# A graph network's edge loop: tiles of 127 edges in groups of 508 in place of 128 in groups of 512

**Profile.** How to read it: one execution, slowest core, us unless ns; L and a number is a source line. 1 busy time by engine, 2 the same in 40 slices (tenths; PEclk the granted TensorE clock), 3 DMA queues, 4 the chain that set the end, 5 groups by cost and what they waited for, 6 DMA issues and landing times. The chain is left out here.

```text
span 4179.6 us, 92300 instructions
## 1 busy us (share of the span) xinstructions
PE 4060.5 (97%) x27708; PEld 2786.3 (67%) x27708; DVE 1175.2 (28%) x2541; ACT 1629.7 (39%) x4107; POOL 3080.6 (74%) x3251
## 2 busy tenths in 40 slices
PE   5799999999999999999999999999999999999998
PEld 3577766666666666666666666666666666666666
DVE  4222222222222222222222222222222222222222
ACT  3344433333333333333333333333333333333334
POOL 3577777777777777777777777777777777777775
PEclk7899999999999999999999999999999999999998
DMA  4211111111111111111111111111111111111111
GB/s 129 48 29 29 29 29 29 29 28 29 28 29 29 28 29 29 29 29 29 29 28 29 29 29 29 29 28 29 29 29 29 29 29 29 28 29 29 29 29 32
DMA packets 199355, 132.74 MB, mean 32 GB/s; under 512 B 143046, under 2 KB 145435, under 8 KB 198882
## 3 DMA queue, kind: packets, MB, share of 16 engines
q0 software_dynamic: 103136, 105.82, 13.3%
q1 hardware_dynamic: 96102, 26.65, 2.9%
q10 hardware_dynamic: 96, 0.02, 0.0%
HBM read 120.97 MB, written 9.60 MB: 31 GB/s over the span
## 5 line engine op out<-in xcount | busy, mean ns | idle before, releaser
L148 POOL DMA_INDIRECT B_g<-B_tab,idx x3223 | 3059.2, 949 | 1035.3 <-issue 988.3
L698 DVE CAST OT<-bank 96x512 bf16<-96x512 f32 x806 | 553.6, 687 | 2621.9 <-PE bank L643 2621.9
L635 PE MATMUL bank<-ident,B_g 128*64 128x128 f32 x6448 | 899.8, 284 | 39.1 <-DMA B_g<-B_tab,idx 16.7
L626 PE MATMUL bank<-h,w 64*128 64x512 f32 x1612 | 911.5, 646 | 0.0
L612 PE MATMUL bank<-w,h 128*128 128x64 f32 x6448 | 897.3, 283 | 0.0
L635 PEld LDWEIGHTS bank<-ident,B_g 128*64 128x64 f32 x6448 | 739.3, 141 | 205.3 <-DMA B_g<-B_tab,idx 178.2
L612 PEld LDWEIGHTS bank<-w,h 128*128 128x128 f32 x6448 | 786.6, 192 | 99.9 <-issue 7.7
L667 ACT ACTIVATE h<-bank,b2c 128x512 f32<-128x512 f32 x806 | 553.8, 687 | 700.7 <-PE bank L626 700.7
L657 ACT ACTIVATE h<-bank 128x256 f32<-128x256 f32 x806 | 309.0, 383 | 1095.8 <-PE bank L612 1095.8
L672 ACT ACTIVATE h<-bank 64x512 f32<-64x512 f32 x806 | 475.7, 590 | 633.0 <-PE bank L635 633.0
L643 PE MATMUL bank<-ident,O 128*96 128x128 f32 x3224 | 535.5, 290 | 14.8 <-DVE O L693 14.8
(11 more groups left out here) (75 smaller groups left out, 688.6 us busy)
## 6 DMA issues: line engine op xcount, KB each, us to landing
B_g<-B_tab,idx POOLq DMA_INDIRECT x3223
A_w<-A_tab SPq DMA_DIRECT2D x806, 12.0 KB
A_tab<-A_p SPq DMA_DIRECT2D x2, 1125.0 KB
big<-zeros SPq DMA_DIRECT2D x5, 322.3 KB
big<-in_src SPq DMA_DIRECT2D x1, 1600.0 KB
big<-in_dst SPq DMA_DIRECT2D x1, 1600.0 KB
out_dram<-o_sb SPq DMA_DIRECT2D x10, 156.2 KB
B_tab<-B_sb SPq DMA_DIRECT2D x2, 750.0 KB
```

What stands on the lines that cost most here:

```text
L148: nc.gpsimd.indirect_dma_start(out=B_g[:, u, j, :], out_offset=None, in_=B_tab[:, :], in_offset=bass.IndirectOffsetOnAxis(ap=idx[:, u, j:j ...
L626: nc.tensor.matmul(z2[b][:, :], w2[:], h1[:, b, :], start=True, stop=True).then_inc(behind_dstready, 1)
L635: last = nc.tensor.matmul(z1[b][0:H1, j * P:(j + 1) * P], B_g[:, u, j, :], ident[:], start=False, stop=(j == T - 1))
L698: nc.vector.tensor_copy(OT[:, b, :], ot_ps[0:KA, :]).then_inc(otc_ready, 1)
```

**Starting point.**

| | before |
|---|---|
| time, median of 3 runs | 4176.7 us (4173.81 to 4186.05) |
| span of the profiled execution | 4179.6 us |
| TensorE matmul busy | 4060.5 us (97%) |
| TensorE weight load busy | 2786.3 us (67%), overlaps the matmuls |
| GpSimd busy | 3080.6 us (74%) |
| ScalarE busy | 1629.7 us (39%) |
| VectorE busy | 1175.2 us (28%) |
| indirect gathers issued by GpSimd | 3223, busy 3059.2 us |
| DMA queue of the gathers | 103136 packets, 105.82 MB, 13.3% of 16 engines' span |

**Task.**

```python
h = relu(layernorm(x))                          # x: (12500, 32) float32
x_j, x_i = h[src], h[dst]                       # 412,500 edges
msg = concatenate([x_i, x_j - x_i])             # 64
m = relu(msg @ W1 + b1)                         # 64
m = relu(m @ W2 + b2)                           # 128
m = relu(m @ W3 + b3)                           # 64
m = m @ W4 + b4                                 # 32
s = segment_sum(m, dst, 12500)
cnt = segment_sum(ones, dst, 12500)
out = x + s / maximum(cnt, 1)
```

**Modification.** A tile has `TP` = 127 edges in place of 128, and a group `GE` = 508 in place of 512. The edges fill 3249 tiles in 813 groups (before: 3223 in 806); the last group has one tile of 4 edges. Everything that runs over the edges of a tile or a group takes 127 partitions or 508 columns, the gather among it. The raw edge lists now have 102 rows of 4064 edges in place of 101 of 4096; the load of the full rows is issued in two row ranges, 0 to 96 and 96 to 101, and what waits for it waits for three transfers in place of two. The general path, which does not run for these inputs, keeps its tiles of 128.

```diff
     T = 4
-    GE = T * P
+    TP = 127
+    GE = T * TP
     GR = 8
     G = -(-E // GE)
...
-    NT = -(-E // P)
+    NT = -(-E // TP)
+    NTG = -(-E // P)
...
-            nc.scalar.activation(idx[:, u, :], src_T[:, bass.ds(g, 1), :].rearrange("p g j -> p (g j)"),
+            nc.scalar.activation(idx[0:TP, u, :], src_T[0:TP, bass.ds(g, 1), :].rearrange("p g j -> p (g j)"),
                                  ACT.Copy).then_inc(idx_ready, 1)
...
                 nc.gpsimd.indirect_dma_start(
-                    out=B_g[:, u, j, :], out_offset=None, in_=B_tab[:, :],
-                    in_offset=bass.IndirectOffsetOnAxis(ap=idx[:, u, j:j + 1], axis=0)).then_inc(b_in[u], 16)
+                    out=B_g[0:TP, u, j, :], out_offset=None, in_=B_tab[:, :],
+                    in_offset=bass.IndirectOffsetOnAxis(ap=idx[0:TP, u, j:j + 1], axis=0)).then_inc(b_in[u], 16)
...
                 def load_ids(raw, arr, s):
-                    sp.dma_start(raw[0:QP - 1, :], arr[0:(QP - 1) * RL].rearrange("(q e) -> q e", e=RL)).then_inc(s, 16)
+                    for q0, q1 in ((0, 96), (96, QP - 1)):
+                        sp.dma_start(raw[q0:q1, :], arr[q0 * RL:q1 * RL].rearrange("(q e) -> q e", e=RL)).then_inc(s, 16)
...
                     for j in range(T):
-                        last = nc.tensor.transpose(bank[n % 2][:, j * QP:(j + 1) * QP],
-                                                   raw[:, r * GE + j * P:r * GE + (j + 1) * P], ident[0:QP, 0:QP])
+                        last = nc.tensor.transpose(bank[n % 2][0:TP, j * QP:(j + 1) * QP],
+                                                   raw[:, r * GE + j * TP:r * GE + (j + 1) * TP], ident[0:QP, 0:QP])
...
-                            nc.tensor.matmul(z3[b][:, 0:T * H3], ones_b[:], b_k[:, 0:1, :].to_broadcast([3, T, H3]), start=True, stop=False)
+                            nc.tensor.matmul(z3[b][0:TP, 0:T * H3], ones_b[:, 0:TP], b_k[:, 0:1, :].to_broadcast([3, T, H3]), start=True, stop=False)
                             for j in range(T):
-                                last = nc.tensor.matmul(z3[b][:, j * H3:(j + 1) * H3], h2[:, b, j * P:(j + 1) * P], w3[:],
+                                last = nc.tensor.matmul(z3[b][0:TP, j * H3:(j + 1) * H3], h2[:, b, j * TP:(j + 1) * TP], w3[:],
...
-                                last = nc.tensor.matmul(seg[b], h3[:, b, j, :], O[:, s, j, :, 0],
+                                last = nc.tensor.matmul(seg[b], h3[0:TP, b, j, :], O[0:TP, s, j, :, 0],
...
-                            nc.tensor.matmul(z2[b][:, :], w2[:], h1[:, b, :], start=True, stop=True).then_inc(behind_dstready, 1)
+                            nc.tensor.matmul(z2[b][:, 0:GE], w2[:], h1[:, b, :], start=True, stop=True).then_inc(behind_dstready, 1)
...
-                            nc.tensor.matmul(z1[b][0:H1, :], A_w[:, u, :], OT[:, b, :], start=True, stop=False)
+                            nc.tensor.matmul(z1[b][0:H1, 0:GE], A_w[:, u, :], OT[:, b, :], start=True, stop=False)
...
-                                last = nc.tensor.matmul(z1[b][0:H1, j * P:(j + 1) * P], B_g[:, u, j, :], ident[:],
+                                last = nc.tensor.matmul(z1[b][0:H1, j * TP:(j + 1) * TP], B_g[0:TP, u, j, :], ident[0:TP, 0:TP],
...
-                                last = nc.tensor.transpose(ot_ps[0:KA, j * P:(j + 1) * P],
-                                                           O[:, s, j, :, :].rearrange("p w k -> p (w k)"), ident[:])
+                                last = nc.tensor.transpose(ot_ps[0:KA, j * TP:(j + 1) * TP],
+                                                           O[0:TP, s, j, :, :].rearrange("p w k -> p (w k)"), ident[0:TP, 0:TP])
...
-                            nc.scalar.activation(h2[:, b, :], z2[b][:, :], ACT.Relu, bias=b2c[:]).then_inc(h2_ready, 1)
+                            nc.scalar.activation(h2[:, b, :], z2[b][:, 0:GE], ACT.Relu, bias=b2c[:]).then_inc(h2_ready, 1)
...
-                            nc.scalar.activation(h1[:, b, :], z1[b][0:H1, :], ACT.Relu).then_inc(h1_ready, 1)
+                            nc.scalar.activation(h1[:, b, :], z1[b][0:H1, 0:GE], ACT.Relu).then_inc(h1_ready, 1)
...
-                            nc.vector.tensor_copy(OT[:, b, :], ot_ps[0:KA, :]).then_inc(otc_ready, 1)
+                            nc.vector.tensor_copy(OT[:, b, :], ot_ps[0:KA, 0:GE]).then_inc(otc_ready, 1)
```

More of the change, by code:

```diff
@@ L328, in table_B @@
                         act.wait_ge(idx_tr, r + 1)
-                        nc.scalar.activation(src_T[:, :, :].rearrange("p (q r) j -> p r j q", r=GR)[:, r, :, :],
-                                             bank[r % 2][:, 0:T * QP].rearrange("p (j q) -> p j q", j=T), ACT.Copy).then_inc(src_cp, 1)
+                        nc.scalar.activation(src_T[0:TP, :, :].rearrange("p (q r) j -> p r j q", r=GR)[:, r, :, :],
+                                             bank[r % 2][0:TP, 0:T * QP].rearrange("p (j q) -> p j q", j=T), ACT.Copy).then_inc(src_cp, 1)
                 square(0)
@@ L344, in _ @@
                 act.wait_ge(src_cp, GR)
-                nc.scalar.activation(idx[:], src_T[:, 0:U, :], ACT.Copy).then_inc(idx_ready, U)
+                nc.scalar.activation(idx[0:TP], src_T[0:TP, 0:U, :], ACT.Copy).then_inc(idx_ready, U)
                 for n in range(PN + 2):
@@ L467, in _ @@
                         half = slice((k - 2) * RH, (k - 1) * RH)
-                        dve.wait_ge(src_in, 32)
+                        dve.wait_ge(src_in, 48)
                         nc.vector.tensor_copy(src_raw[:, half], src_i[:, half]).then_inc(src_fp, 1)
@@ L478, in _ @@
                         mean(k + 3)
-                dve.wait_ge(dst_in, 32)
+                dve.wait_ge(dst_in, 48)
                 nc.vector.tensor_scalar(base_i[:], dst_i.rearrange("q (r e) -> q r e", e=GE)[:, :, 0], float(N - W), None,
@@ L513, in _ @@
                         dve.wait_ge(idx_tr, GR + r + 1)
-                        nc.vector.scalar_tensor_tensor(out=rel_T[:, :, :].rearrange("p (q r) j -> p r j q", r=GR)[:, r, :, :],
-                                                       in0=bank[r % 2][:, 0:T * QP].rearrange("p (j q) -> p j q", j=T),
+                        nc.vector.scalar_tensor_tensor(out=rel_T[0:TP, :, :].rearrange("p (q r) j -> p r j q", r=GR)[:, r, :, :],
+                                                       in0=bank[r % 2][0:TP, 0:T * QP].rearrange("p (j q) -> p j q", j=T),
                                                        scalar=-(W - 1) / 2,
-                                                       in1=base_bc[:].rearrange("p (q r) -> p r q", r=GR)[:, r, :].unsqueeze(1).to_broadcast([P, T, QP]),
+                                                       in1=base_bc[0:TP].rearrange("p (q r) -> p r q", r=GR)[:, r, :].unsqueeze(1).to_broadcast([TP, T, QP]),
                                                        op0=ALU.add, op1=ALU.subtract).then_inc(dst_cp, 1)
                 rel = rel_T[:, :, :].rearrange("p g j -> p (g j)")
-                full, part = E // P, E % P
+                full, part = E // TP, E % TP
                 dve.wait_ge(dst_cp, GR)
-                link(nc.vector.tensor_reduce(far[:, 0:1], rel[:, 0:full], AX.X, ALU.max, apply_absolute_value=True))
+                link(nc.vector.tensor_reduce(far[0:TP, 0:1], rel[0:TP, 0:full], AX.X, ALU.max, apply_absolute_value=True))
                 if part:
@@ L656, in step @@
                             unless_zero(act, seg_ready, g - 3)
-                            nc.scalar.activation(h3[:, b, :, 0:H3], z3[b][:, 0:T * H3].rearrange("p (j d) -> p j d", j=T),
+                            nc.scalar.activation(h3[0:TP, b, :, 0:H3], z3[b][0:TP, 0:T * H3].rearrange("p (j d) -> p j d", j=T),
                                                  ACT.Relu).then_inc(h3_ready, 1)
@@ L692, in step @@
                             s, b = (u + 1) % U, (u + 1) % 2
-                            nc.vector.tensor_tensor(O[:, s, :, :, :].rearrange("p j w k -> p j (w k)"),
-                                                    rel_T[:, bass.ds(g + 1, 1), :].rearrange("p g j -> p (g j)").unsqueeze(2).to_broadcast([P, T, KA]),
-                                                    iota_w[:].rearrange("p j w k -> p j (w k)"), ALU.is_equal).then_inc(o_ready, 1)
+                            nc.vector.tensor_tensor(O[0:TP, s, :, :, :].rearrange("p j w k -> p j (w k)"),
+                                                    rel_T[0:TP, bass.ds(g + 1, 1), :].rearrange("p g j -> p (g j)").unsqueeze(2).to_broadcast([TP, T, KA]),
+                                                    iota_w[0:TP].rearrange("p j w k -> p j (w k)"), ALU.is_equal).then_inc(o_ready, 1)
                             dve.wait_ge(ot_ready, g + 2)
                             unless_zero(dve, z1_ready, g)
-                            nc.vector.tensor_copy(OT[:, b, :], ot_ps[0:KA, :]).then_inc(otc_ready, 1)
+                            nc.vector.tensor_copy(OT[:, b, :], ot_ps[0:KA, 0:GE]).then_inc(otc_ready, 1)
```

(20 more changed lines are left out.)

**Estimate beforehand.** The prediction took GpSimd's back-to-back gathers to bound the loop over edge groups. It summed 4176.7 us, 33 for 26 more gathers and 1 for the last group running as a full one to 4211 us, range 3945 to 4226 us.

**After the run.** Run time went up by 126.4%.

The changed kernel takes 9457.5 us (9441.53 to 9458.16, 4 runs) against 4175.26 us for the kernel before (4168.52 to 4186.05, 4 runs): 2.264 times as long, 95% interval 2.260 to 2.268.

The account below looks back on a forecast made before the run.

Parts of the forecast that it names:

- What bounds the kernel: Loop over edge groups: GpSimd, issuing gathers back to back, 1.256 us each and 5.02 us for four; TensorE follows.
- The 0.3 us of slack: TensorE in the loop: groups come every 5.01 us but can stand 4.71 us apart, about 0.3 us spare per group.
- The price of a gather of 127 rows: GpSimd's gathers in the loop: cost goes per instruction, so 127 rows take the same 1.256 us as 128.
- The step to the other side: Loop gathers: on one DMA queue GpSimd may finish sooner; below 1.18 us TensorE sets pace, about 3960 us; faster 0.33.
- The 26 more gathers: GpSimd's loop: 3249 gathers in place of 3223 add 33 us on the path that sets the end.
- Narrower matmuls and activations: Loop work at 508 columns for 512: only shortens work that has slack, so no gain.

**Why the prediction was wrong.**

The main cause: here a gather by GpSimd takes a time that goes by n/k, where n is its row count and k the largest number up to 16 that divides n. 128 rows are 8 for each of 16 shares and take 0.95 us; 127 is prime, all 127 rows are one share, and the gather takes 2.56 us. With the 0.3 us of issue between two, the gather's period goes from 1.27 to 2.88 us (idle time included: (3059.2 + 1035.3) / 3223 and (8321.8 + 1040.2) / 3249), and 3249 of them make 9362 us of the 9456 us of the profiled execution. That the row count does this alone was shown from both sides. With the gathers of the changed kernel put back to 128 rows the kernel took 4221.3 us, 0.78% more than the kernel before (0.60 to 0.97%). With the gathers of the kernel before cut to 127 rows, so that the last edge of each tile lacks its source part, and no other change, it took 9356.2 us.

That it is n/k, and not the row count, its oddness or its rest by 16, was shown with the gathers of the kernel before at 32 row counts in turn (the rows above the count left out): 126 rows took 0.99 us (9 to a share), 125 rows 1.21 (25), 124 rows 1.30 (31), 122 rows 1.69 (61), 113 rows 2.37 (113), 121 rows 1.01 (11), and 31 rows, one share of 31, took 1.27 us, within 0.03 us of the 124. The medians lie on 0.87 us + 13.4 ns x n/k within 0.03 us.

The Trainium skill has the rule of the shares in "DMA: Bandwidth & Descriptors", section "Why a DMA increments its semaphore by 16 and not by 1": the program that writes the DMA's descriptors picks, as the number k of DMA engines, the largest k up to 16 that divides the slowest dimension of both sides, and the page names 127 partitions as a case with k = 1. The traces agree: n/k puts the 32 measured durations in order, but for 0.04 us. The same section notes that some direct copies from GpSimd spread 127 partitions over all 16 engines; the indirect gather here doesn't behave so, at 2.56 us against 0.97 for 128 rows.

Point by point:

- What bounds the kernel. The prediction had GpSimd's back-to-back gathers as the bound, with TensorE 0.3 us a group behind it. The bound was right, and this is why a longer gather reached the time in full: busy time on gathers rose by 5262.6 us, the span by 5276.5 us. The 0.3 us of slack were not tested by a run. In the kernel before, GpSimd waited for another engine in its loop (for the gathers' indices) only 14 times, from 68 to 4132 us (total us, times, longest us):

```profile
POOL B_g L148 <- ACT idx L136: 16.9, 14, 12.9
```
- The price of a gather of 127 rows, the term that failed. The prediction took it as the 1.256 us of the 128 row gather, since it read the last gather as one of 84 rows that takes 0.94 us like the rest. That reading was wrong: the last tile has 84 edges, but the gather has no row limit and fetched 128 rows, with indices of zero behind the edges. The changed kernel shows the same thing, with its last gather of 2.55 us for a tile of 4 edges. So the trace of the kernel before held only one row count, and nothing in it spoke for or against a price by rows. And even a real gather of 84 rows would have told nothing of 127, as it takes 0.96 us at 6 rows to a share.
- The step to the other side. The prediction saw that 127 has no factor up to 16 and that the gather might go to one queue, but priced it in one direction only: GpSimd might be done sooner, 3960 us. The regrouping is what happened, and its sign was the opposite: each further row in a share adds 13.4 ns to GpSimd's instruction, and nothing is saved where there are fewer shares. The range, 3945 to 4226 us, had no room for it.
- The 26 more gathers. Forecast at 33 us. With 128 row gathers and all else changed the kernel took 37 us more (4221.3 against 4184.0 us, with 25 to 41 us as the interval), so this term was about right, and it is 0.7% of the loss that was measured.
- Narrower matmuls and activations: no gain, as forecast. VectorE and ScalarE are busy for the same time (1175.2 and 1180.6 us, 1629.7 and 1640.4 us).
- TensorE's clock. Its granted clock fell from 0.97 in the loop of the kernel before to 0.52, half speed (1.2 of 2.4 GHz), once the gathers left it waiting in each group, and its matmuls lengthened (the transposes of the gathered rows from 284 to 424 ns). This is a consequence and costs little more: 6975.8 us over 813 groups are 8.6 us a group, under the 11.5 us that four gathers take. Of the 5276.5 us, 5269.8 lie between the starts of the first and the last gather. The rest of the kernel behind that last start takes 60.3 us in place of 47.7, at a granted clock of 0.50 in place of 0.62; how much of these 12.6 us is the clock was not isolated. With the gathers alone put back, the clock was 0.964 over the span again.

What stays open is where in the instruction the 13.4 ns a row are spent. Halving the bytes of each row left it at 2548 ns, the first gather, with nothing in flight ahead of it, took 2.71 us, and each gather's packets begin only after its instruction has ended (0.66 us later at least), so it is neither the data nor a backlog. That it is the writing of the shares' descriptors one after the other is likely, but not shown.

**What to carry to other kernels.**

Where GpSimd's indirect DMAs set the pace, choose a large row count with a large factor up to 16: 128, 126, 120 and 112 rows cost 0.95 to 0.99 us here, 124 cost 1.30, 122 cost 1.69 and 127 cost 2.56. If a tile has an awkward number of useful rows, gather the padded 128 and let the matmul ignore the rest; that alone brought 9457 us back to 4221. And before a short last tile is taken as a measurement of a smaller size, read in the code whether the instruction is smaller at all, or only its contents.

**What the runs showed of the hardware that was not expected.**

- A gather of 4 rows costs 0.90 us and one of 128 rows 0.97: up to 8 rows to a share, all counts that ran lie between 0.86 and 0.98 us.
- The packets change too: 32 for a gather of 128 rows, 144 for one of 127 rows. The engines' time on the gathers' queue grew from 13.3% of 4179.6 us to 33.8% of 9456.1 us, 2.8 to 15.7 us of engine time for each gather, for one row less. It hid behind GpSimd: in the kernel with rows of half the bytes this share was 41.4%, and a gather took 2548 ns there as here.
- The packets' sizes in the traces show the shares. A gather of 128 rows is 16 packets of 2048 bytes, 8 rows each, and 16 of 4 bytes. One of 127 rows is 7 packets of 4096 bytes and one of 3840, which are 127 rows of 256 bytes, 16 packets of 4 bytes, and besides these 105 packets of 64 bytes and 15 of 60. These 120 add up to 15 times 127 pieces of 4 bytes, as if each share without rows had a small piece for each row of the one that has them. Counted in this way for each row count, with k shares of n/k rows and 16 - k of n/k small pieces, the sizes and numbers of all 154816 packets of the kernel with 32 row counts come out exactly. The 120 small packets take 13.5 of the 15.7 us of engine time, the rows 2.1.
- The first gather of the changed kernel starts at 62.53 us. In the kernel before it starts at 68.42 us:

```profile
68.42 1.10 POOL L148 DMA_INDIRECT B_g<-B_tab,idx  x1 [30.15 <-DMA B_tab<-B_sb]
```

The edge lists' loads in two row ranges (96 and 5) are part of the change ahead of that point, and with the gathers put back to 128 rows the start was at 60.32 us. But the loads are not shown to be the reason: with the gathers of the kernel before cut to 127 rows, and its loads as they were, the start was at 62.30 us:

```profile
62.30 2.71 POOL L149 DMA_INDIRECT B_g<-B_tab,idx  x1 [25.17 <-issue]
```

The reason stays open, and it matters little: 6 us of 9457.
